# Router and squared-sum products of the second FFN on four groups of 32 array columns, in one PSUM bank

## The diff under test

In the second FFN the four products of ten columns of each tile write to different partitions of one PSUM bank (PX, its first 512 columns): router rows of half 0 to partitions 0 to 9, of half 1 to 32 to 41, the squared sum of half 0 to partition 64, of half 1 to 96, the last two with a single column of ones as weights. The order in which they are issued is the same. Behind the loop the rows are copied to the same partitions of SBUF in four copies instead of two; sixteen products instead of eight turn them, into PA, PB and both banks of PX; four small copies instead of one gather them. The mean row needed by the correction product now lies on partition 32 for half 1, so the negative sums of A are also made on partition 32, by 32 more products in the first pass. The first FFN keeps its own ten-column products.

```diff
@@ pe_first_pass
             for j in range(DT):
-                t.matmul(PA[0:1, 0:128], ONES[:, 0:1], at(j), start=(j == 0), stop=(j == DT - 1))
+                for k in range(2):
+                    t.matmul(PA[32 * k:32 * k + 1, 0:128], ONES[:, 0:1], at(j),
+                             start=(j == 0), stop=(j == DT - 1))
                 mm = t.matmul(PA[:, 512:520], ONES[:, :], WR1[:, j * 10 + 1:j * 10 + 9],
@@ pe_route
-            for b in range(8):
+            if F == 1:
+                for b in range(4):
+                    blk = slice(b * 128, (b + 1) * 128)
+                    t.matmul(PA[:, b * 10:(b + 1) * 10], LGS[0:10, blk], IDF[0:10, :],
+                             start=True, stop=True)
+                    t.matmul(PB[:, b * 10:(b + 1) * 10], LGS[32:42, blk], IDF[32:42, :],
+                             start=True, stop=True)
+                    t.matmul(PX[:, b:b + 1], LGS[64:65, blk], ONESF[64:65, 0:1],
+                             start=True, stop=True)
+                    mm = t.matmul(PX[:, 512 + b:513 + b], LGS[96:97, blk], ONESF[96:97, 0:1],
+                                  start=True, stop=True)
+                mm.then_inc(tTS, 1)
+            for b in range(8 if F == 0 else 0):
                 mm = t.matmul(PA[:, b * 10:(b + 1) * 10], LGS[0:10, b * 128:(b + 1) * 128],
-                              IDF[:, :], start=True, stop=True)
+                              IDF[0:10, :], start=True, stop=True)
...
             for k in range(2):
-                mm = t.matmul(half(PC, k), ASN[:, :], LGS[0:1, k * CH:(k + 1) * CH],
+                row, c0 = (32 * k, 0) if F == 1 else (0, k * CH)
+                mm = t.matmul(half(PC, k), ASN[row:row + 1, :], LGS[row:row + 1, c0:c0 + CH],
                               start=False, stop=True)
@@ pe_out_low
             t.wait_ge(aXC, i + 1)
-            pe_low(t, XB2[i % 2], i, i == 0)
+            for k in range(2):
+                t.matmul(half(PC, k), at(i), half(XB2[i % 2], k), start=(i == 0), stop=False)
             t.wait_ge(aSq, DT + i + 1)
-            pe_sq(t, RLB, i == DT - 1)
+            for k in range(2):
+                t.matmul(PX[32 * k:32 * k + 10, 0:CH], WR1[:, i * 10:(i + 1) * 10],
+                         half(XB2[i % 2], k), start=(i == 0), stop=(i == DT - 1))
+            for k in range(2):
+                mm = t.matmul(PX[64 + 32 * k:65 + 32 * k, 0:CH], ONES[:, 0:1], half(RLB, k),
+                              start=(i == 0), stop=(i == DT - 1))
+            mm.then_inc(tSq, 1)
@@ ac_route
+            if F == 1:
+                sc.activation(LGS[64:65, 0:CH], PX[64:65, 0:CH], AF.Copy)
             sc.activation(LGS[0:10, 0:CH], half(PX, 0)[0:10, :], AF.Copy).then_inc(aLG, 1)
@@ dv_route
-            v.tensor_copy(LGS[0:10, CH:TOK], half(PX, 1)[0:10, :]).then_inc(vLG, 1)
+            if F == 0:
+                v.tensor_copy(LGS[0:10, CH:TOK], half(PX, 1)[0:10, :]).then_inc(vLG, 1)
+            else:
+                v.tensor_copy(LGS[96:97, 0:CH], PX[96:97, 0:CH])
+                v.tensor_copy(LGS[32:42, 0:CH], PX[32:42, 0:CH]).then_inc(vLG, 1)
...
-            v.tensor_copy(TS[:, :], PA[:, 0:80]).then_inc(vCh, 1)
+            if F == 0:
+                v.tensor_copy(TS[:, :], PA[:, 0:80]).then_inc(vCh, 1)
+            else:
+                v.tensor_copy(ts3()[:, 0:4, 0:9],
+                              PA[:, 0:40].rearrange("p (b k) -> p b k", b=4)[:, :, 0:9])
+                v.tensor_copy(ts3()[:, 4:8, 0:9],
+                              PB[:, 0:40].rearrange("p (b k) -> p b k", b=4)[:, :, 0:9])
+                v.tensor_copy(ts3()[:, 0:4, 9], PX[:, 0:4])
+                v.tensor_copy(ts3()[:, 4:8, 9], PX[:, 512:516]).then_inc(vCh, 1)
```

More of the change, by code:

```diff
@@ L114, in build_program @@
         IDB = sb("IDB", [128, 128], BF16)
-        ASN = sb("ASN", [1, 128], F32)
+        ASN = sb("ASN", [33, 128], F32)
         WR1 = sb("WR1", [128, DT * 10], BF16)
         SQW = sb("SQW", [128, 10], BF16)
-        IDF = sb("IDF", [10, 10], F32)
+        IDF = sb("IDF", [42, 10], F32)
         WSB = sb("WSB", [128, 8], F32)
@@ L316, in pe_route @@
                 t.wait_ge(vWS, 1)
-                t.wait_ge(dSML, 32)
+                t.wait_ge(dSML, 48)
             else:
                 t.wait_ge(vX2, DT)
-            for b in range(8):
+            if F == 1:
[11 more added lines that the diff above has]
+            for b in range(8 if F == 0 else 0):
                 mm = t.matmul(PA[:, b * 10:(b + 1) * 10], LGS[0:10, b * 128:(b + 1) * 128],
-                              IDF[:, :], start=True, stop=True)
-            mm.then_inc(tTS, 1)
+                              IDF[0:10, :], start=True, stop=True)
+            if F == 0:
+                mm.then_inc(tTS, 1)
             for k in range(2):
-                mm = t.matmul(half(PC, k), ASN[:, :], LGS[0:1, k * CH:(k + 1) * CH],
+                row, c0 = (32 * k, 0) if F == 1 else (0, k * CH)
+                mm = t.matmul(half(PC, k), ASN[row:row + 1, :], LGS[row:row + 1, c0:c0 + CH],
                               start=False, stop=True)
@@ L602, in dv_first_pass @@
             v.wait_ge(tWS, 1)
-            v.tensor_scalar(ASN[:, :], PA[0:1, 0:128], -1.0 / D, None, ALU.mult)
+            v.tensor_scalar(ASN[0:1, :], PA[0:1, 0:128], -1.0 / D, None, ALU.mult)
+            v.tensor_scalar(ASN[32:33, :], PA[32:33, 0:128], -1.0 / D, None, ALU.mult)
             v.tensor_scalar(WSB[:, :], PA[:, 512:520], 1.0 / D, None, ALU.mult).then_inc(vWS, 1)
@@ L635, in dv_route @@
             v.wait_ge(vCh, b + 7)
-            v.wait_ge(dSML, 32)
+            v.wait_ge(dSML, 48)
             v.tensor_tensor(lg3(), lg3(), over_b(BRB[:, :]), ALU.add).then_inc(vCh, 1)
@@ L820, in _ @@
                     s.dma_start(BRB[:, :], br_d).then_inc(dSML, 16)
-                    s.dma_start(IDF[:, :], idn_d[0:10, 0:10]).then_inc(dSML, 16)
+                    s.dma_start(IDF[0:10, :], idn_d[0:10, 0:10]).then_inc(dSML, 16)
+                    s.dma_start(IDF[32:42, :], idn_d[0:10, 0:10]).then_inc(dSML, 16)
             s.wait_ge(vLP, 1)
```

## The program it belongs to

```python
def ffn(x, A, B, Wr, br):                       # H=8 experts, r=16, D=4096
    scores = H * softmax(einsum('bsd,hd->bsh', x, Wr) + br)
    low = einsum('bsd,hrd->bshr', x, A)
    return 2.0 * einsum('bshr,hor,bsh->bso', low, B, scores)

def attn(x, Wq, Wo, kv_cache, block_table):     # 32 heads, 8 kv heads, 8192 keys
    q = rope(x @ Wq); K, V = kv_cache[block_table]
    return softmax(q @ K.T / sqrt(128)) @ V @ Wo

x = x + 0.5 * ffn(layernorm(x), A, B, Wr, br)
x = x + attn(layernorm(x), Wq, Wo, kv_cache, block_table)
x = x + 0.5 * ffn(layernorm(x), A, B, Wr, br)
```

## The kernel as it stood

| | |
|---|---|
| time, median of 3 runs | 3153.86 us (3152.91 to 3154.99) |
| the profiled execution: its time, its span | 3154.31 us, 3152.7 us |
| spans of the 8 cores | 3144.6 to 3152.7 us |
| granted TensorE clock, mean of each core | 0.991 to 0.993 |
| TensorE busy | 3030.3 us (96%), 13516 matmuls |
| VectorE, ScalarE busy | 2481.6 us (79%), 2284.1 us (72%) |

### One profiled run, no edit

One profiled execution on the slowest core, in us unless ns is written; L12 is line 12 of the kernel. 1 busy time (PEld: TensorE's weight loads), 2 busy tenths in 40 slices (PEclk: granted clock), 3 DMA queues, 4 the chain that ended last, 5 costly groups with the idle time before them and its releaser, 6 DMA issues.

```text
span 3152.7 us, 44301 instructions; the slowest of 8 cores (3144.6 to 3152.7 us)
## 1 busy us (share of the span) xinstructions
PE 3030.3 (96%) x13516; PEld 1292.4 (41%) x13516; DVE 2481.6 (79%) x2280; ACT 2284.1 (72%) x2382; POOL 121.9 (4%) x234
## 2 busy tenths in 40 slices
PE   7899999999999999999999999999999999999995
PEld 2334444444444444444444444444444334444441
DVE  3589999999999999999999999999999960000005
ACT  4578888888888888888888888888888861111110
POOL 0100000001000100000000000000100000000000
PEclk9899999999999999999999999999999999999998
DMA  8610032004100411140123003200310356533327
GB/s 242 112 33 18 18 55 34 17 18 66 24 18 18 71 18 19 31 62 18 20 41 53 17 18 50 38 17 17 58 31 11 73 153 142 121 67 68 67 46 273
DMA packets 61177, 179.15 MB, mean 57 GB/s; under 512 B 7956, under 2 KB 16276, under 8 KB 56340
## 3 DMA queue, kind: packets, MB, share of 16 engines
q0 software_dynamic: 33120, 104.99, 20.9%
q1 hardware_dynamic: 27828, 71.32, 6.9%
HBM read 251.11 MB, written 21.76 MB: 87 GB/s over the span
## 4 chain that ended last, share of the span: by engine, by line
PE 89%; ACT 4%; issue 3%; DVE 2%; DMA 1%; DVEq 0%; ACTq 0%; POOL 0%; SPq 0%; POOLq 0%
PE PC L414 17%; PE PB L397 15%; PE PA L397 13%; PE PX L384 13%; PE PX L414 8%; PE PB L453 7%; PE PA L453 7%; PE PX L426 2%; PE PX L423 2%; ACT PT L564 2%; PE PX L286 1%; PE PC L284 1%; PE PX L292 1%; DVE ACC L699 1%; ACT QC L564 1%
## 5 line engine op out<-in xcount | busy, mean ns | idle before, releaser
L699 DVE TENSOR_TENSOR ACC<-ACC,PT 128x1024 f32<-128x1024 f32 x1242 | 1451.5, 1218 | 45.6 <-ACT PT L564 34.9
L564 ACT ACTIVATE PT<-PA 128x1024 bf16<-128x1024 f32 x714 | 734.0, 1028 | 98.6 <-PE PA L397 57.8
L564 ACT ACTIVATE PT<-PB 128x1024 bf16<-128x1024 f32 x714 | 733.5, 1027 | 91.3 <-PE PB L397 59.5
L384 PE MATMUL PX<-XB,WQ 128*128 128x512 bf16 x1984 | 669.2, 379 | 15.5 <-ACT RL L538 15.5
L699 DVE TENSOR_TENSOR ACC<-ACC,QC 128x1024 f32<-128x1024 f32 x543 | 643.9, 1217 | 17.7 <-ACT QC L564 13.3
L397 PE MATMUL PB<-QC,KT 128*128 128x512 bf16 x2048 | 608.7, 379 | 24.9 <-ACT PT L564 13.3
L397 PE MATMUL PA<-QC,KT 128*128 128x512 bf16 x2048 | 608.7, 379 | 11.7 <-ACT PT L564 7.5
L414 PE MATMUL PC<-PT,VT 128*128 128x512 bf16 x1892 | 562.6, 379 | 0.0
L564 ACT ACTIVATE QC<-PA 128x1024 bf16<-128x1024 f32 x310 | 318.8, 1028 | 42.7 <-PE PA L397 29.9
L564 ACT ACTIVATE QC<-PB 128x1024 bf16<-128x1024 f32 x310 | 318.5, 1028 | 41.4 <-PE PB L397 29.6
L397 PEld LDWEIGHTS PB<-QC,KT 128*128 128x128 bf16 x2048 | 185.2, 97 | 315.3 <-issue 128.2
(11 more groups left out here) (190 smaller groups left out, 1594.5 us busy)
## 6 DMA issues: line engine op xcount, KB each, us to landing
WQ<-wq POOLq DMA_DIRECT2D x64, 512.0 KB, 5.4
XB<-wo POOLq DMA_DIRECT2D x32, 1024.0 KB, 8.5
KT<-kt POOLq DMA_DIRECT2D x64, 256.0 KB, 4.2
VT<-vt POOLq DMA_DIRECT2D x64, 256.0 KB, 4.3
QC<-x SPq DMA_DIRECT2D x20, 512.0 KB, 18.8
XB<-x SPq DMA_DIRECT2D x19, 512.0 KB, 7.8
QQ<-QQ SPq DMA_DIRECT2D x128, 64.0 KB, 2.1
y<-XB SPq DMA_DIRECT2D x10, 512.0 KB, 9.9
```

The lines of the kernel that those rows point to most:

```text
L384: mm = t.matmul(PQ, wq(h, j), half(xb(j), tt), start=(j == 0), stop=(j == DT - 1))
L564: sc.activation(pslot(s), SC[s % 2][:, :], AF.Exp, bias=-SHIFT, scale=ISQ).then_inc(aP, 1)
L699: v.tensor_tensor(acc(tt), acc(tt), pslot(s), ALU.add).then_inc(vAcc, 1)
```

## Timing with the edit

Change in run time: -0.68%.

The kernel after takes 0.9932 of the time before (95% interval 0.9903 to 0.996), so it is 0.7% faster: 3131.81 and 3132.83 us against 3152.91 to 3154.99 us.

What follows compares the result with a forecast made beforehand. TensorE was taken to bound the output projection. From 3153.9 us, less 18.5 us saved, plus 3 us behind the last tile and 2.5 us in the first pass, it forecast 3141 us, range 3133 to 3156 us.

Steps and rivals of the forecast that it cites:

- The step that was right: Output projection, tile's end: TensorE sets the pace, and four products on four column groups need little more than one.
- price for imperfect overlap: Output projection, tile's end: four narrow products side by side estimated at 0.3 to 0.45 us instead of 0.96 us.
- The saving: Output projection: 0.58 us less per tile from the four narrow products, 18.5 us over 32 tiles.
- The additions: Added work behind the last tile, about 3 us, and in the first pass, some 2.5 us.
- the part behind the loop: Behind the last tile: doubled row copies, sixteen small products and four gathering copies add about 3 us.
- The second row copy: Behind the last tile: VectorE and ScalarE each copy twice where they copied once for 0.68 us, +0.7 us.
- The sixteen small products: Behind the last tile: sixteen products replace eight that took 1.92 us, adding 1.2 to 2 us.
- The four gathering copies: Behind the last tile: four copies stand for one of 0.24 us, adding 0.6 us.
- 32 more products were priced: First pass: 32 more products of 128 columns delay a nearly limiting TensorE by 0.05 to 0.1 us each, some 2.5 us.
- The way to the other side: Output projection: products run serially or drain at column-group changes, 0.96 us stays, about 3160 us; chance of slower by over 0.2%: 0.09.

## Review

### Why the prediction was right in its direction and wrong in its size

**The main cause: the four narrow products of a tile run at the same time.** The output projection is bound by TensorE, and each of its 32 tiles ends with four products of at most ten weight columns and 512 tokens. The distance from tile to tile is taken between the products with the first FFN's B, two of which close each tile. When all four write to the partitions of one group of 32 columns, they run one after another; when they write to four groups, they start together and take one step of 0.214 us instead of four. From tile to tile this makes 15.10 us instead of 15.74 us, on every core. Kernels with two groups lie where two steps put them, at 15.31 us: with the pairs in one bank, with the pairs in two banks, and with router rows on one group and squared sums on the other. So the distance goes by the largest number of products that share a column group:

| products on the fullest group | kernel | tile to tile |
|---|---|---|
| 4 | before | 15.74 us |
| 2 | two groups, one bank | 15.31 us |
| 2 | two groups, two banks | 15.31 us |
| 2 | a group for each kind, in either order | 15.31 us |
| 1 | after | 15.10 us |

The differences are 0.43 and 0.21 us, two steps and one. Among the kernels with two on a group, neither the bank, nor the ten or one weight columns, nor whether a product accumulates onto rows just written changes it. The Trainium skill, "TensorE: Matmul & The Clock Gate", Part 3, measures three column tiles at 2.38 times the speed, with starts some 4 ns apart; here the four products start within the 0.01 us that the timeline resolves, and four steps became one.

**The step that was right.** The prediction said that the products are paced by TensorE, that four side by side would cost little more than one, and that the kernel would be faster. Its measured 0.7% bears that out. It could show no row in which column groups overlapped, and so kept a price for imperfect overlap.

**The saving was sized too low.** The prediction put the four products at 0.3 to 0.45 us and the saving at 0.58 us for each of 32 tiles, 18.5 us. Measured are 0.31 us and 0.64 us a tile. Between the first and the last tile the whole projection is 19.2 us shorter (486.46 to 467.24 us on seven cores of eight each; that is thirty distances at 0.64 us, as each tile's narrow products are issued behind the next tile's wide ones, and the first distance, 14.24 us, has none in it). The last four narrow products fall behind the last tile, and give 0.21 us there; the four before them fall where TensorE waits for the last tile's addition anyway.

**The additions were sized far too high, and this is the step that failed.** The prediction took 3 us for the part behind the loop and 2.5 us for the first pass, 5.5 us together. Measured are 0.7 us and 0.2 us, 0.9 us together.
- Behind the loop, from the last tile's addition to the end of the softmax product, the median of the cores went from 16.5 to 17.2 us. The second row copy of 0.7 us was priced rightly. The sixteen small products were taken as twice the work of eight, +1.2 to 2 us; they took 1.89 us against 1.92 us. They read from four groups of rows, write to four banks and start four at a time, with 0.21 us from one start to the next on a group; the eight, all on one group, went through at about 0.11 us for each of their 16 recorded instructions. So four groups did twice the work in the same time, and not four times. No run separates the groups of rows from the banks here. The four gathering copies, priced at +0.6 us, overlap one another and cost 0.2 us more than the one. The 0.21 us of the last four products goes off.
- In the first pass 32 more products were priced at 0.05 to 0.1 us each. They write to a column group of their own and start together with the product ahead of them (the profile lists each pair with the 0.27 us of one). A turn of that loop went from 0.313 to 0.320 us, 0.2 us in all.

So the prediction let products run side by side where the change was about them, and charged the other added products in full, though they too lie on separate groups.

**The rest is the slowest core, and as far as the traces show it is chance.** The metric is the slowest of eight cores. Where the cores stand when the projection begins differed by 7 us among them before and by 5.5 us after, while their median hardly moved (2591.34 and 2590.91 us); so no effect of the change is seen there. In the profiled execution of the kernel before, the slowest core began its first B product at 2595.58 us, 4.2 us behind the median core's 2591.34, and spent 15.93 us on the first distance where the other seven spent 14.24 us. In the kernel after, the slowest core was 2.3 us behind the median, and its first distance was 14.24 us. Of the 22.4 us between the two spans, 2.3 us are the earlier start of the projection and 1.7 us the first distance. The median of the eight spans fell by 18.4 us, from 3147.6 to 3129.2 us: the 19.2 us of the projection, less 0.7 us behind it, the remainder being small shifts in other stages. The times of the runs fell by about 21.5 us. With other measurements of the kernel before, taken beside the two-group kernel (3150.89 to 3151.82 us), the same 3132.3 us is 19 us below. The measured 3131.81 and 3132.83 us lie just under the range, which began at 3133 us. Of the 8.7 us between the forecast of 3141 us and their mean, 4.6 us are the additions and 0.7 us the saving; the remaining 3.4 us are put down to the slowest core, which no run isolates. With additions of 0.9 us the forecast would have been 3136 us.

**The way to the other side, that the products run one after another whatever columns they use,** is excluded by the four starts at one time (2985.95 us in the timeline after) and by the steps of the table. With it the distance would have stayed at 15.74 us.

### What to carry to other kernels

Count the products of few output rows that share a group of 32 columns on a busy TensorE: the stretch costs one step (0.214 us for 512 columns) for each product on the fullest group, and those on the other groups came free. Give each its own group and keep the issue order as it suits the waits. Then price what is added the same way. 32 more narrow products on a column group of their own cost 0.2 us in all, while a further copy in series (0.7 us for 512 columns) is paid in full. With small products on groups of rows, don't count on this: doubling eight to sixteen cost nothing when all sixteen were spread over four groups, but 1.6 us when eight more were put on a second group beside eight on the first (3.4 us against 1.78 us).

### What the runs showed of the hardware that was not expected

- Products can begin out of the order of issue. With the order router 0, router 1, squared sum 0, squared sum 1, routers on one column group and sums on another, squared sum 0 started at 2991.87 with router 0, and router 1 at 2992.09. The distance of tiles, 15.313 us, was to 0.004 us that of the order that alternates the groups (15.309 us). The Trainium skill, "TensorE: Matmul & The Clock Gate", Part 3, states that matmuls start strictly in order; this measurement differs, and it decides here.
- With two column groups, the weights for the second pair of products were loaded (2991.77, 0.09 us) while the first pair on the same two groups (from 2991.76) was running, with all 128 rows in use. The passage from wide to narrow weights and back still costs about 0.09 us each way, before and after alike. Ahead of the narrow products, their first load starts only 0.42 us after the last wide one has ended.
- Float products of ten rows and fewer that alternate between groups of rows start 0.21 us apart on each group, and on all groups in use at a time: from the first start to that of the product behind them, sixteen such products (32 recorded instructions) took 1.70 us on four groups and 3.40 us on two. Eight of them (16 instructions) all on one group took 1.78 us in the kernel before, about 0.11 us each, so spreading small float products over only two groups made them hardly faster.
